# Attention scores and maximum tiles issued as four 32-column matmuls instead of full-width and half-array ones

**Profile.** The page is one execution under the profiler, slowest core; times in us unless marked ns, Lnnn a source line. Parts: engine busy times, 40 slices in busy tenths (PEclk is TensorE's granted clock), DMA queues, the critical chain, the costliest instruction groups (busy, mean ns, idle before and its releaser), DMA issues. The chain is left out here.

```text
span 4859.6 us, 81487 instructions
## 1 busy us (share of the span) xinstructions
PE 4283.8 (88%) x22448; PEld 1800.1 (37%) x22448; DVE 3301.5 (68%) x4089; ACT 2624.0 (54%) x5088; POOL 473.6 (10%) x859
## 2 busy tenths in 40 slices
PE   4759999999999966999999276999999999994788
PEld 3312222222222236777777141222222222222555
DVE  2578888888888835222112367888888888864898
ACT  1218787787778831333333022877877877882111
POOL 6100000000000000111111400000000000000000
PEclk8769999999999985999999686999999999997899
DMA  2220111111111011444444231111111111101000
GB/s 38 74 81 26 39 38 34 33 39 38 34 34 39 21 54 64 170 167 159 154 154 156 63 108 52 41 37 33 41 40 36 35 41 40 38 15 60 8 14 13
DMA packets 173382, 286.81 MB, mean 59 GB/s; under 512 B 75475, under 2 KB 129062, under 8 KB 167974
## 3 DMA queue, kind: packets, MB, share of 16 engines
q1 hardware_dynamic: 156950, 156.47, 10.9%
q0 software_dynamic: 16016, 125.37, 7.5%
HBM read 227.71 MB, written 53.22 MB: 58 GB/s over the span
## 5 line engine op out<-in xcount | busy, mean ns | idle before, releaser
L451 DVE TENSOR_REDUCE Bc_tile_max<-Bc_ps_max 128x1 f32<-128x1024 f32 x1024 | 1205.0, 1220 | 205.3 <-PE Bc_ps_max L367 201.9
L451 DVE TENSOR_REDUCE Ac_tile_max<-Ac_ps_max 128x1 f32<-128x1024 f32 x1024 | 1204.4, 1220 | 197.0 <-PE Ac_ps_max L367 193.5
L429 ACT ACTIVATE Bc_probs<-Bc_ps_s 128x512 f32<-128x512 f32 x2048 | 1085.3, 596 | 356.5 <-PE Bc_ps_s L383 354.7
L429 ACT ACTIVATE Ac_probs<-Ac_ps_s 128x512 f32<-128x512 f32 x2048 | 1085.1, 596 | 349.5 <-PE Ac_ps_s L383 347.7
L383 PE MATMUL Ac_ps_s<-Ac_q_rows,Ac_k_rows 99*128 99x512 bf16 x2048 | 628.6, 389 | 21.8 <-issue 15.9
L383 PE MATMUL Bc_ps_s<-Bc_q_rows,Bc_k_rows 105*128 105x512 bf16 x2048 | 626.5, 388 | 20.3 <-issue 14.4
L393 PE MATMUL Ac_ps_o<-Ac_probs,Ac_v_ones 128*32 128x512 f32 x4096 | 553.1, 612 | 0.2
L1482 DVE SCALAR_TENSOR_TENSOR Me_prod<-Me_ps_h,Me_wts,Me_gated 128x256 f32<-128x256 f32 (+1 forms) x273 | 131.7, 483 | 619.6 <-ACT Me_gated L1454 602.5
L393 PE MATMUL Bc_ps_o<-Bc_probs,Bc_v_ones 128*32 128x512 f32 x4096 | 551.1, 610 | 0.1
L1422 PE MATMUL Me_ps_h<-Me_rows_t,Me_wts 128*128 128x256 f32 (+1 forms) x2184 | 492.4, 382 | 7.4 <-DMA Me_wts<-in_experts,Me_which 7.4
L1422 PEld LDWEIGHTS Me_ps_h<-Me_rows_t,Me_wts 128*128 128x128 f32 (+1 forms) x2184 | 385.7, 181 | 102.7 <-issue 28.4
(11 more groups left out here) (296 smaller groups left out, 3391.0 us busy)
## 6 DMA issues: line engine op xcount, KB each, us to landing
M_slot_out<-Me_outs SPq DMA_DIRECT2D x39, 256.0 KB
Ac_q_rows<-A_parts_q SPq DMA_DIRECT2D x128, 64.0 KB
Ac_k_rows<-A_parts_k SPq DMA_DIRECT2D x64, 128.0 KB
Ac_spread<-A_inv SPq DMA_DIRECT2D x128, 64.0 KB, 1.9
Bc_q_rows<-B_parts_q SPq DMA_DIRECT2D x128, 64.0 KB
Bc_k_rows<-B_parts_k SPq DMA_DIRECT2D x64, 128.0 KB
Bc_spread<-B_inv SPq DMA_DIRECT2D x128, 64.0 KB, 1.9
A_parts_q<-Ap_partsq SPq DMA_DIRECT2D x24, 256.0 KB, 2.4
```

What stands on the lines that cost most here:

```text
L429: nc.scalar.activation(probs[n % PROBS][:], ps_s[bank_turn(h, n) % 3][:], ACT.Exp, scale=scale).then_inc(exp_done, 1)
L451: nc.vector.tensor_reduce(tile_max[:, h.slot % 2, n // QB, n % QB // MW:n % QB // MW + 1], ps_max[p % 2][:].rearrange("p a n -> p (a n)"), ...
```

**Timings so far.**

| what | value |
|---|---|
| median of 3 runs | 4861.99 us |
| profiled execution, time | 4861.41 us |
| profiled execution, span | 4859.6 us |
| TensorE busy | 4283.8 us, 88% |
| VectorE busy | 3301.5 us, 68% |
| ScalarE busy | 2624.0 us, 54% |
| reduction of two maximum tiles (L451) | 1220 ns each, 1,024 per layer |
| exponential of a score tile (L429) | 596 ns each, 2,048 per layer |

**Task.**

```python
# L0 (L1: no latent and no biases on q, k, v; a bias slope * (j - i) is added to the scores,
# and the scores are divided by SCALE)
q = (x @ Wq + bq).reshape(B, S, H, Dh)          # B 2, S 2048, H 16, Dh 16
latent = x @ Wl + bl
k = (latent @ Wk + bk).reshape(B, S, H, Dh)
v = (latent @ Wv + bv).reshape(B, S, H, Dh)
scores = jnp.einsum('bihd,bjhd->bhij', q, k) * SCALE
attn = jax.nn.softmax(scores, axis=-1)
out = jnp.einsum('bhij,bjhd->bihd', attn, v).reshape(B, S, D)
out = out @ Wo + bo
```

**Modification.** A maximum tile and a score tile are now each made by four matmuls of 32 stationary columns, writing partitions 0-31, 32-63, 64-95 and 96-127 of the tile, as the value products' matmuls do. The half-array pairs and `low_half` with its loads are gone. A maximum tile now contracts over all product rows (96 or 102 in place of 48 or 54), the same rows that the scores use without the three of the maximum. The rows of queries and keys are stored in another order and loaded in 6 (8) transfers instead of 14 (18). Maximum tiles are issued two after the first two scores and two after the other two, instead of all four after the first two.

```diff
-        KX = 3 * HEAD_DIM
-        KX_ALL = KX + BIAS
-        KS = KX_ALL + 3 * HEAD_DIM
+        KD = 6 * HEAD_DIM
+        KS = KD + BIAS
         KM = KS + 3
-        LOADS = 14 + (4 if bias_rows else 0)
+        LOADS = 6 + (2 if bias_rows else 0)
...
-        low_half = [sb(f"low_half{s}", [128, SEQ + SEQ // 2], BF16) for s in range(4)]
...
-            def two_for_max(h, t, m):
-
-                n = t * QB + 2 * m
+            def one_for_max(h, t, kb):
+                n = t * QB + kb
                 if n == 0:
                     pe.wait_ge(loaded[h.slot], h.fills * 16 * LOADS)
-                if h.at_least(1) or n >= 4:
+                if kb % 2 == 0 and (h.at_least(1) or n >= 4):
 
                     pe.wait_ge(max_reduced, h.n * NM + n // 2 - 1)
-                banks = ps_max[n // 2 % 2][:, 0, :], ps_max[n // 2 % 2][:, 1, :]
-                q, k, low = q_rows[h.slot], k_rows[h.slot], low_half[h.slot]
-                nc.tensor.matmul(banks[0], q[0:KX_ALL, t:SEQ:KT], k[0:KX_ALL, 2 * m * 512:(2 * m + 1) * 512],
-                                 start=True, stop=True)
-                nc.tensor.matmul(banks[1], low[64:64 + KX_ALL, t:SEQ:KT],
-                                 low[64:64 + KX_ALL, SEQ + m * 512:SEQ + (m + 1) * 512], start=True, stop=True
-                                 ).then_inc(max_scored, 1)
+                for c in range(0, 128, 32):
+                    m = nc.tensor.matmul(ps_max[n // 2 % 2][c:c + 32, kb % 2, :],
+                                         q_rows[h.slot][0:KS, c * KT + t:(c + 32) * KT:KT],
+                                         k_rows[h.slot][0:KS, kb * 512:(kb + 1) * 512], start=True, stop=True)
+                if kb % 2:
+                    m.then_inc(max_scored, 1)
...
-                nc.tensor.matmul(ps_s[x % 3][:, 0, :], k_rows[h.slot][0:KM, kt * 128:(kt + 1) * 128],
-                                 q_rows[h.slot][0:KM, qb * 512:(qb + 1) * 512], start=True, stop=True).then_inc(scored, 1)
+                for c in range(0, 128, 32):
+                    m = nc.tensor.matmul(ps_s[x % 3][c:c + 32, 0, :], k_rows[h.slot][0:KM, kt * 128 + c:kt * 128 + c + 32],
+                                         q_rows[h.slot][0:KM, qb * 512:(qb + 1) * 512], start=True, stop=True)
+                m.then_inc(scored, 1)
...
                     if found:
-                        two_for_max(h.ahead(found[0]), found[1], 0)
-                        two_for_max(h.ahead(found[0]), found[1], 1)
+                        one_for_max(h.ahead(found[0]), found[1], 0)
+                        one_for_max(h.ahead(found[0]), found[1], 1)
                     for qb in range(2, 4):
                         score(h, j * QB + qb)
+                    if found:
+                        one_for_max(h.ahead(found[0]), found[1], 2)
+                        one_for_max(h.ahead(found[0]), found[1], 3)
                     if j:
                         times_v(h, j - 1)
```

More of the change, by code:

```diff
@@ L224, in load @@
-                sp.dma_start(k_low[64 + 2 * D:64 + 3 * D, :, :], odd_blocks(0)).then_inc(loaded[h.slot], 16)
-                if bias_rows:
[L226 to L232, removed]
+                q, k = q_rows[h.slot], k_rows[h.slot]
@@ new lines, in load @@
+                for part, copies, at in ((0, 3, 0), (1, 2, 3), (2, 1, 5)):
+                    a, b = at * HEAD_DIM, (at + copies) * HEAD_DIM
+                    sp.dma_start(q[a:b, :], parts_q[part, bass.ds(h.n, 1), :, :].to_broadcast(
+                        [copies, HEAD_DIM, SEQ])).then_inc(loaded[h.slot], 16)
+                    sp.dma_start(k[a:b, :], parts_k[0:copies, bass.ds(h.n, 1), :, :].rearrange("c a d n -> c (a d) n")
+                                 ).then_inc(loaded[h.slot], 16)
@@ L234, in place_max @@
+                if bias_rows:
+                    for rows, table in ((q, bias_rows[0]), (k, bias_rows[1])):
+                        sp.dma_start(rows[KD:KS, :], table[bass.ds(h.n, 1), :, :].rearrange("a d n -> (a d) n")
+                                     ).then_inc(loaded[h.slot], 16)
             def place_max(h):
@@ L397, in _ @@
             for t in range(KT):
-                for m in range(2):
-                    two_for_max(Head(0, 0), t, m)
+                for m in range(4):
+                    one_for_max(Head(0, 0), t, m)
             for t in range(AHEAD):
-                for m in range(2):
-                    two_for_max(Head(0, 1), t, m)
+                for m in range(4):
+                    one_for_max(Head(0, 1), t, m)
             def step(h, after):
```

**Forecast.** TensorE was taken to bound the kernel. Per turn, scores +0.06, maximum tiles +0.53 and joints -0.10 gave +0.49 us, over 980 turns +480 us: 5345 us, 8 in 10 between 5090 and 5700.

**Effect.** Run time stayed within half a per cent, up by 0.47%.

The changed kernel takes 4886.71 us (median of 6 runs, 4869.26 to 4898.40) against 4862.06 us (4860.83 to 4864.28) for the kernel before. The ratio is 1.0047, with a 95% interval of 1.0028 to 1.0065: slower by about half a per cent, where +10% was forecast.

The account below looks back on a forecast made before the run.

Parts of the forecast that it names:

- a bf16 round costs 0.265 to 0.28 us: TensorE's scores and maximum tiles: each becomes a round at 0.28 us, against 0.265 per score before; scores +0.06 us a turn.
- one array shape gives back 0.10 us at the joints: TensorE's turn: second pair takes 0.32 where the first takes 0.27, value products perhaps as much again; -0.10 us.
- the maximum tiles lose their partner: TensorE's maximum tiles: four rounds of 0.28, 1.12 us, in place of two side-by-side pairs at 0.59; +0.53 us a turn.
- TensorE alone sets the turn: First attention: TensorE busy 984 of 1,000 us, VectorE 863, ScalarE 780; what is added to TensorE's turn lengthens the kernel.
- The rival of a faster kernel: TensorE's turn: rounds overlap at 0.20 us, value products 0.90, turn 2.50 us, kernel 4705 us; faster given 0.06.
- The rival of a much slower kernel: TensorE's turn: issuing 32 small matmuls holds a round at 0.33 us or more, about 5850 us; no chance of its own.
- The clock and the loads: TensorE over the first attention: granted clock 0.98, the 2.4 GHz level; fewer loads remove nothing that is waited for.

**Why the prediction was wrong.**

The forecast was 5345 us (5090 to 5700), with 92% for slower; the kernel took 4886.71 us. It is slower, ratio 1.0047 (1.0028 to 1.0065), so the side was right, but by 25 us and not by 480, outside the range. That the side was right is luck: with a round at the 0.215 us that it takes, the forecast's own terms come to 4 x (0.215 - 0.265) + (4 x 0.215 - 0.59) - 0.10 = -0.03 us a turn, which is faster, and what made the kernel slower is a wait that the forecast did not have.

Below, a turn is TensorE's work for one key tile, a round is four 32-column matmuls side by side, which make one tile, and a joint is the step from a matmul of one array shape to one of another.

**What set the outcome.** The change takes away every change of array shape in TensorE's turn, and this pays almost exactly for the two more rounds that the maximum tiles need; a new wait for ScalarE then tips it to slower. Per turn, by distances between starts: four changes of shape gone, 0.10 + 0.10 + 0.10 + 0.14 = -0.44 us; a wait of the second pair for VectorE gone, -0.05; two more rounds of 0.215, +0.43; the wait of the fourth score for the exponential that frees its buffer, +0.12. Together +0.06; over both layers the ordinary turns have a mean of 2.723 for 2.668. Over 980 turns that is some +54 us, and 44 turns without maximum tiles, 2.18 us each where they took 2.40, give back some 10. Another 23 us lie outside this account: turns that are longer than the others by over 0.35 us (28 before, 19 after, the longest 8.3 us), mostly with TensorE idle, no wait shown, and matmuls at a slower pace behind it, cost 75 us beyond an ordinary turn before and 52 us after. Why is open, and the six runs of the changed kernel spread over 29 us. With the wait for ScalarE taken away, by issuing one maximum tile ahead of the fourth score, the kernel took 4785.14 us, 1.6% faster than before.

**That a bf16 round costs 0.265 to 0.28 us: this step failed, and it carried the sum.** The forecast took the price from two full-width scores in 0.54 us, halved. But that distance holds one score-to-score step of 0.22 and one step onto another array shape, 0.32. The trace of before had three scores in 0.82 us, the last of them lasting 0.39, which gives 0.22. In the changed kernel a round of four takes 0.215. For eight rounds the error is 8 x 0.065 = 0.52 us a turn, more than the whole +0.49 that was forecast. It also meant that the cost of the joints was counted into the matmuls, and so kept where the change removes it. The value products were read in the same way, as two rounds of 0.50; they are 0.86 and a joint of 0.14.

**That one array shape gives back 0.10 us at the joints: right in kind, mis-sized.** The four joints gave back 0.44. Of this, 0.30 lay inside the blocks of scores and maximum pairs that the forecast replaced whole by eight rounds, and so belongs to the error above; beside them only the 0.14 behind the value products was left for this term. So the turn that the forecast's terms add up to, 8 x 0.28 + 1.00 - 0.10 = 3.14 us, was missed by 0.52 in the rounds and 0.04 here, less the 0.12 of the wait: 2.70. Two runs with the same streamed columns show that the cost hangs on the changes: with scores and maximum tiles both full-width (two changes of shape a turn) the kernel took 5023.73 us, with only the scores full-width (six changes) 5545.96 us, against 4785.14 us with none. That is 0.24 and 0.78 us a turn, 0.12 to 0.13 for a change. The Trainium skill says in "TensorEngine Tiling (Array Packing)", Key Properties, that changing the tiling mode drains TensorE. A cost of 0.12 to 0.13 us at each change agrees with that, though these runs don't show that it is a drain.

**That the maximum tiles lose their partner: right.** Four rounds, 0.86 us, stand where two pairs stood, 2 x 0.22 without joints and waits. With the scores alone made as four 32-column matmuls, and the half-array pairs kept, the kernel took 4747.86 us, 2.4% faster than before. With the maximum tiles as 32-column matmuls too it took 4785.14 us in the better of the two orders tried. The loss lies in the maximum tiles' part.

**That TensorE alone sets the turn: incomplete.** With TensorE at 8 x 0.215 + 0.86 = 2.58 us of work, the three score buffers matter: the fourth score is ready for issue 1.08 us after the turn's first, and its buffer is free only at 1.18. The prediction named no wait for ScalarE. Nor did it see that in the kernel before the second maximum pair of a turn already waited 0.05 us for VectorE's reductions, which is why making only the scores narrow brought 0.12 and not 0.24 us a turn: from then on that pair waits about 0.25 us in every second turn.

**The rival of a faster kernel, 4705 us, had the mechanism.** It spoke of overlapping rounds with hidden loads at 0.20 us and value products at 0.90; measured were 0.215 and 0.86. With these the turn is 2.58, and with the wait for ScalarE taken away it was 2.61, where this rival had 2.50. It got little weight for the reason that same-shape neighbours cost 0.265, the same misread row. The rival of a much slower kernel, rounds of 0.33 us or more and about 5850 us, did not show. Its sum is loose too: 8 x 0.33 + 1.00 gives 5822 us, and 5724 us with the 0.10 for the joints taken off.

**The clock and the loads: right but for a few us.** The granted clock over 500 to 1500 us is 0.99 for 0.98, the 2.4 GHz level in both. The forecast gave the fewer transfers nothing; TensorE waits for them only at the head of each layer, 24.7 and 24.0 us where it was 27.0 and 27.4.

**What to carry to other kernels.**

Price a matmul from the distance between two starts of the same shape, and price the joint to the next shape by itself; a block's length divided by its count mixes the two. Count the changes of array shape in TensorE's loop: here each costs about 0.12 us, some half of a 512-column bf16 matmul, so splitting a matmul into four narrow ones to match its neighbour can pay, while giving up a half-array pair for the same end costs a full round per pair. When TensorE's turn gets shorter, look for the buffers that the other engines free, and try the order before judging the change.

**What the runs showed of the hardware.**

- Four 32-column bf16 matmuls over 512 columns, side by side, take no more time than one full-width one: 0.215 against 0.22 us from start to start, although four times as many loads and matmuls are issued.
- A change between full-width and 32-column matmuls costs 0.10 to 0.16 us. In every such joint the load starts with its matmul; between equal shapes it starts some 0.2 us ahead. Whether the cost is the load that can't run ahead, or a drain that keeps it from doing so, these runs don't separate.
- The loads that run ahead use the same rows of the array as the matmuls under way (96, 99 and 128 rows). In the changed kernel the four loads of a turn's second score, 99 rows, begin at 1000.09 us, with the first score's matmuls on the same 99 rows, and those of the first maximum tile at 1000.30 us, ahead of its matmuls at 1000.52. The Trainium skill says in "TensorE: Matmul & The Clock Gate", The mechanism, that loads overlap with matmuls under way only when their row groups differ. The profile shows otherwise, and the measurement decides; it fits what the same section says just before, that a load for the background weight buffer is pulled ahead too.
